# An LSTM with a residual on one core: the early steps rescheduled, one fp32 step fewer, the pair scheme from step 24, and a new order inside h's product

## The chip, the cores and the metric

The kernel runs on one core of one Trainium2 chip. The metric is the device time of one execution in microseconds (us). Three runs of the kernel before gave 671.57, 672.95 and 673.27 us; their median is 672.95 us. The trace comes from one further, profiled execution.

## The reference, cut to what matters

```python
xz = jnp.einsum('ntd,dk->ntk', x, Wx) + b        # x: 32 x 128 x 512, Wx: 512 x 2048
def step(carry, xz_t):                           # 128 steps, one after the other
    prev_h, prev_c = carry                       # 32 x 512 each
    z = xz_t + prev_h @ Wh                       # Wh: 512 x 2048
    ai, af, ao, ag = jnp.split(z, 4, axis=1)
    i, f, o, g = sigmoid(ai), sigmoid(af), sigmoid(ao), tanh(ag)
    next_c = f * prev_c + i * g
    next_h = o * jnp.tanh(next_c)
    return ((next_h, next_c), next_h)
_, hs = jax.lax.scan(step, (h0, zeros), jnp.swapaxes(xz, 0, 1))
return x + jnp.swapaxes(hs, 0, 1)
```

## The kernel before

**Layout.** The batch has 32 rows, so the result z of one step, 32 x 2048, is laid out as four strips (NS = 4) of 32 partitions, each with 512 columns: the gates i, f, o, g of a quarter of the hidden units. The contraction over 512 has KC = 4 parts of 128. `product_kc` (lines 222 to 226) issues the four matmuls of one such part, one a strip, 128x512 each; the prediction calls this a chunk. z has six buffers (U = 6), one bank of PSUM each, used in turn by step number.

**Number formats.** Steps below N32 = 7 use fp32 operands for h and for x (w32, hT, x_all). Later steps use fp16 with a split: w = w_hi + w_lo, h = hT_hi + hT_lo, and three products of four chunks each (hi x hi, hi x lo, lo x hi), so XU = 12 chunks for x and 12 for h. The splits need common scales, powers of two that come from the largest mean magnitude of each operand: ScalarE or VectorE makes the means (`x_mean`, `w_magn`), GpSimd reduces over the partitions, VectorE works out the scales in `weight_scale` and `common_scales`. A z that sums scaled products starts from a bias that is scaled by s_both (`seed`). ScalarE makes w_hi of Wh, x_hi and the hi halves of the pair operands, VectorE makes the rest (`split_lo`, `split_x`, `xa_rest`, `t_rest`).

**Two ways to do x.** From step 7 to TS - 1 = 27 x is done directly, 12 chunks a step, up to AHEAD = 5 steps ahead of h. From step TS = 28 on, x is done for two steps together by a scheme of seven block products of 256 columns in place of eight (`even_block`, `odd_block`; `block_product` issues four matmuls of 128x256 per unit). Each step of it then issues 84 such matmuls. It needs sums of blocks of Wx (`t_sum` by VectorE, in place in w32; their hi and lo halves by `t_half` on ScalarE and `t_rest` on VectorE) and sums of x (`x_sums`, `xa_hi_*`, `xa_rest`), and copies between banks (`after_even`, `after_odd`). The pair products start two pairs ahead: TensorE issues the first at steps 24 and 25.

**Order of the work.** Each engine has a program of its own; semaphores tie them together, and the order within each is written by hand. Steps 0 to 29 are straight-line code, steps 30 to 119 a loop of fifteen passes of six steps, steps 120 to 127 straight-line code again. In each step TensorE issues h's product (`h_part`, lines 255 ff.) and then x's product for a later step. After h's last matmul ScalarE computes the gates, VectorE the cell in two halves (`cell`), turns c and o by 32x32 blocks, ScalarE takes tanh of the turned c in two halves, and VectorE multiplies it with the turned o into hT_hi, which releases TensorE. In `cell` both halves of o are turned before that multiplication. VectorE then makes hT and hT_lo and the output y.

The early extra work is placed by step number in each engine's list: for VectorE wx_hi and four pieces of wx_lo come before step 0, three more in step 0, wh's scale in step 0, the scales for x and the last piece in step 1, wh_lo in steps 2 to 5, Wx's block sums in steps 6 to 11, 14 and 15, their lo parts in steps 16 to 23. For ScalarE, three means of x come in step 0 ahead of the seed, wh_hi in steps 1 to 4, two means of x a step in steps 5 to 10 and one in step 11, the hi parts of the block sums in steps 15 to 22. TensorE's x chunks are 12 a step below step LAG = 8, then 11.

At the very start TensorE writes zeros to each bank of z with fp16 matmuls, 13 groups of four for the last bank (OPEN = 13), 18 groups in all.

## Time and profile before

| what | value |
|---|---|
| median of three runs | 672.95 us |
| the profiled execution | 673.82 us |
| its span, first to last instruction | 672.0 us |
| TensorE (PE) busy | 654.9 us (97%) |
| VectorE (DVE) busy | 521.3 us (78%) |
| ScalarE (ACT) busy | 416.0 us (62%) |
| mean granted TensorE clock | 0.999 |
| DMA | 8.9, 9.7 and 7.0 tenths busy in the first three slices of 16.8 us, then near 0 |

A matmul's record reaches beyond the start of the next matmul, since they are pipelined; so TensorE can show as busy through a short stall, and the distance between starts is what counts. All times are in us from the start of the span. An x48 behind a row means 48 instructions merged.

### The profile page before, as it was taken

The page shows a single profiled execution, that of the slowest core. Times are in us where ns is not written, and L with a number is a line of the kernel's source. Part 1 is how long each engine was busy: PE and PEld are TensorE (multiplying, and loading weights), DVE is VectorE, ACT ScalarE, POOL GpSimd, SP SyncE. Part 2 cuts the span into 40 slices and gives each one's busy share as a digit, 9 for nine tenths or more (in the row PEclk, how much of TensorE's full clock was granted, in tenths as well). Part 3 has the DMA queues.
Part 4 walks back from the last instruction along what each step waited for, and adds up shares of the span by engine and source line. Part 5 has one row for each costly group of instructions (what it writes and reads, how often), then busy time and mean ns, then how long its engine had stood idle before and what let it go on. Part 6 is the DMA issues. An engine that isn't in the chain of part 4 may idle for free.

```text
span 672.0 us, 38500 instructions
## 1 busy us (share of the span) xinstructions
PE 654.9 (97%) x15736; PEld 425.7 (63%) x15736; DVE 521.3 (78%) x2449; ACT 416.0 (62%) x1464; POOL 1.9 (0%) x8
## 2 busy tenths in 40 slices
PE   7989999999999999999999999999999999999994
PEld 2323444444667777776777777777777767777762
DVE  3977787788787878778787878878787877878764
ACT  2575895775666666566666656666665656666552
POOL 0000000000000000000000000000000000000000
PEclk9999999999999999999999999999999999999999
DMA  8970000000000000000000000000000000000000
GB/s 326 414 290 10 18 10 19 18 12 18 20 12 20 16 16 8 16 16 11 12 16 16 8 16 16 15 8 16 16 8 16 16 16 8 16 16 8 18 19 17
DMA packets 13154, 26.20 MB, mean 39 GB/s; under 512 B 1456, under 2 KB 9904, under 8 KB 12080
## 3 DMA queue, kind: packets, MB, share of 16 engines
q1 hardware_dynamic: 13104, 25.50, 10.1%
q8 instruction: 36, 0.59, 0.4%
q14 instruction: 14, 0.11, 0.1%
HBM read 17.10 MB, written 8.39 MB: 38 GB/s over the span
## 4 chain that ended last, share of the span: by engine, by line
PE 87%; DVE 8%; DMA 2%; ACT 2%; issue 1%; SPq 0%; POOL 0%; ACTq 0%; DVEq 0%
PE z L224 53%; PE z L266 33%; DMA wx<-in_wx 2%; DVE wx_lo L589 1%; DVE c L633 1%; DVE wx_hi L769 1%; DVE wh_lo L589 1%; ACT wh_hi L498 1%; DVE ig L627 1%; DVE c L622 1%; ACT ifo L391 0%; DVE wx_magn L762 0%; DVE cT L638 0%; DVE oT L652 0%; ACT z L405 0%
## 5 line engine op out<-in xcount | busy, mean ns | idle before, releaser
L391 ACT ACTIVATE ifo<-z 128x128 f32<-128x128 f32 x256 | 71.8, 281 | 189.3 <-PE z L224 186.9
L266 PE MATMUL z<-wh,wx 128*32 128x256 f16 x4800 | 148.8, 273 | 0.0
L622 DVE TENSOR_TENSOR c<-ifo,c 128x64 f32<-128x64 f32 x256 | 57.6, 225 | 103.8 <-ACT ifo L391 103.4
L266 PEld LDWEIGHTS z<-wh,wx 128*32 128x32 f16 x4800 | 131.1, 97 | 10.7
L224 PE MATMUL z<-wh_hi,hT_hi 128*32 128x512 f16 x1936 | 126.2, 380 | 5.5 <-DVE hT_hi L675 5.5
L224 PE MATMUL z<-wh_lo,hT_hi 128*32 128x512 f16 x1936 | 125.9, 379 | 0.0
L224 PE MATMUL z<-wh_hi,hT_lo 128*32 128x512 f16 x1936 | 125.9, 379 | 0.0
L266 PE MATMUL z<-wx_hi,wx 128*32 128x256 f16 x2400 | 112.1, 273 | 0.0
L402 ACT ACTIVATE tanhcT<-cT 128x64 f32<-128x64 f32 x256 | 65.8, 257 | 39.8 <-DVE cT L638 34.7
L224 PEld LDWEIGHTS z<-wh_hi,hT_lo 128*32 128x32 f16 x1936 | 53.7, 97 | 50.7
L224 PEld LDWEIGHTS z<-wh_lo,hT_hi 128*32 128x32 f16 x1936 | 53.7, 97 | 50.7
L224 PEld LDWEIGHTS z<-wh_hi,hT_hi 128*32 128x32 f16 x1936 | 43.3, 95 | 47.5 <-DVE hT_hi L675 30.1
L266 PEld LDWEIGHTS z<-wx_hi,wx 128*32 128x32 f16 x2400 | 66.3, 97 | 10.9
L266 PE MATMUL z<-wx_lo,wx 128*32 128x256 f16 x1200 | 68.3, 273 | 0.0
L392 ACT ACTIVATE g<-z 128x64 f32<-128x64 f32 x256 | 59.3, 232 | 0.0
L675 DVE TENSOR_TENSOR hT_hi<-tanhcT,oT 128x64 f16<-128x64 f32 x242 | 49.3, 204 | 10.9
L633 DVE TENSOR_TENSOR c<-c,ig 128x64 f32<-128x64 f32 x256 | 57.6, 225 | 0.0
L638 DVE STREAM_TRANSPOSE cT<-c 128x64 f32<-128x64 f32 x256 | 56.4, 220 | 0.3
L627 DVE TENSOR_TENSOR ig<-ifo,g 128x64 f32<-128x64 f32 x256 | 55.9, 218 | 0.0
L398 ACT ACTIVATE ifo<-ifo,scl 128x128 f32<-128x128 f32 x121 | 48.6, 402 | 3.9
L660 DVE SCALAR_TENSOR_TENSOR y<-hT,scl,x_all 128x128 f32<-128x128 f32 x121 | 41.9, 347 | 0.3 <-issue 0.2
L679 DVE TENSOR_TENSOR hT_lo<-hT,hT_hi 128x128 f16<-128x128 f32 x121 | 35.4, 292 | 6.6 <-DVE hT L676 0.3
(79 smaller groups left out, 790.4 us busy)
## 6 DMA issues: line engine op xcount, KB each, us to landing
out_y<-y SPq DMA_DIRECT2D x64, 128.0 KB, 1.7
x_all<-in_xT SPq DMA_DIRECT2D x15, 512.0 KB, 15.9
wx<-in_wx SPq DMA_DIRECT2D x4, 1024.0 KB, 11.6
wh<-in_wh SPq DMA_DIRECT2D x4, 1024.0 KB, 18.8
x_all<-in_xT SPq DMA_DIRECT2D x1, 320.0 KB, 3.1
bias_raw<-in_bias SPq DMA_DIRECT2D x1, 256.0 KB, 2.8
x_all<-in_xT SPq DMA_DIRECT2D x1, 192.0 KB, 21.6
hT<-in_h0T SPq DMA_DIRECT2D x1, 64.0 KB, 15.1
```

What stands on the lines that cost most here:

```text
L224: mm = pe.matmul(z[u][j * B:(j + 1) * B, :], stationary[:, cols + kc * B:cols + (kc + 1) * B], moving[:, kc * W + j * G:kc * W + (j + 1) * ...
L266: mm = pe.matmul(z[u][j * B:(j + 1) * B, part * H2:(part + 1) * H2], a[:, first + i * B:first + (i + 1) * B], b(i, j), start=False, stop=True,
L391: nc.scalar.activation(ifo_if[:, :, s], z_if[:, :, s], ACT.Sigmoid, scale=unscale).then_inc(if_ready, 1)
L392: nc.scalar.activation(g[:, s], z[u][:, 3 * HS + s.start:3 * HS + s.stop], ACT.Tanh, scale=unscale).then_inc(g_ready, 1)
L398: nc.scalar.activation(ifo[:, 2 * HS:3 * HS], ifo[:, 2 * HS:3 * HS], ACT.Copy, scale=scale).then_inc(os_ready, 1)
L402: nc.scalar.activation(tanhcT[:, s], cT[:, s], ACT.Tanh).then_inc(tanhc_ready, 1)
L622: nc.vector.tensor_tensor(c[:, s], ifo[:, HS + s.start:HS + s.stop], c[:, s], ALU.mult).then_inc(fc_ready, 1)
L627: nc.vector.tensor_tensor(ig[:, halves[k]], ifo[:, halves[k]], g[:, halves[k]], ALU.mult).then_inc(ig_ready, 1)
L633: nc.vector.tensor_tensor(c[:, halves[k]], c[:, halves[k]], ig[:, halves[k]], ALU.add).then_inc(c_ready, 1)
L638: nc.vector.transpose(cT[:, halves[k]], c[:, halves[k]]).then_inc(cT_ready, 1)
L660: nc.vector.scalar_tensor_tensor(out=y[:, u, :], in0=hT[:, :], scalar=unscale, in1=x_all[:, bass.ds(t * XC, XC)], op0=ALU.mult, op1=ALU.ad ...
L675: nc.vector.tensor_tensor(hT_hi[:, s], tanhcT[:, s], oT[:, s], ALU.mult).then_inc(hi_ready, 1)
```

## The change

- N32 goes from 7 to 6: step 6 does h in fp16. Its x product stays in fp32 (NX32 = 7); ScalarE multiplies that bank of z by s_both in step 4 (`rescale`), and TensorE waits for it ahead of h's product.
- TS goes from 28 to 24: four steps of direct x products are replaced by pair products, which TensorE now begins at step 20. What prepares them moves four steps or so ahead: block sums in VectorE's steps 5 to 12, hi parts in ScalarE's 12 to 19, lo parts in VectorE's 13 to 20.
- x's chunks follow a list of due counts, X_DUE: 12 a step up to step 5, 10.42 on average in steps 6 to 19, 7 in step 20, 4 in step 21.
- The early lists of VectorE and ScalarE are reordered: three wx_lo pieces before step 0, wh's maximum in step 0, seeds ahead of means and of wh_hi pieces, wh_lo by step 4. Fewer tiny operations make the scales.
- The parts of step 7's x product are done in another order, hi x hi, lo x hi, hi x lo, with a wait for each two pieces of wx_lo.
- `h_part` takes the first half of h with both halves of the weights (4 chunks) before it waits for the second half of h.
- VectorE turns the second half of o between the two halves of hT_hi.
- The opening has one fp16 group a bank and then three groups of fp32 zero matmuls of 384 columns.

```diff
-    TS = 28
+    TS = 24
-    N32 = 7
+    N32 = 6
+    NX32 = 7
-    LAG = 8
-    OPEN = 13
+    X_DUE = [XU * (t + AHEAD + 1) for t in range(N32)]
+    X_DUE += [X_DUE[-1] + 1042 * (t - N32 + 1) // 100 for t in range(N32, TS - 4)]
+    X_DUE += [X_DUE[-1] + 7, XU * TS]
+    OPEN = 3
+    ZC = U * XC // 2
...
             def h_part(t, u, k):
-                for kc in range(KC):
-                    if kc % 2 == 0:
-                        pe.wait_ge(hi_ready, 2 * (t - N32) + kc // 2 + 1)
-                    if kc == 0 and k is not None:
+                for half in range(2):
+                    pe.wait_ge(hi_ready, 2 * (t - N32) + half + 1)
+                    if half == 0 and k is not None:
                         pe.wait_ge(c22_added, k)
-                    product_kc(u, hT_hi, w_hi[1], 0, kc, False)
-                product(u, hT_hi, w_lo[1], 0, False)
+                    for w in (w_hi[1], w_lo[1]):
+                        for kc in (2 * half, 2 * half + 1):
+                            product_kc(u, hT_hi, w, 0, kc, False)
...
-                for k in range(OPEN if i == U - 1 else 1):
-                    for j in range(NS):
-                        mm = pe.matmul(z[i][j * B:(j + 1) * B, :], zeros[:, 0:B], zeros[:, 0:G], start=True, stop=True)
+                for j in range(NS):
+                    mm = pe.matmul(z[i][j * B:(j + 1) * B, :], zeros[:, 0:B], zeros[:, 0:G], start=True, stop=True)
+                if i == U - 1:
+                    for k in range(OPEN):
+                        for j in range(NS):
+                            mm = pe.matmul(z[i][j * B:(j + 1) * B, 0:ZC], zeros32[:, 0:B], zeros32[:, 0:ZC],
+                                           start=False, stop=True, skip_group_check=True)
...
-                    for i in range(XU if t < LAG else XU - 1 if t < TS - 4 else XU // 3):
-                        if done < XU * min(TS, t + AHEAD + 1):
-                            x_part(done // XU, done // XU % U, done % XU, 1)
-                            done += 1
+                    while t < TS - 2 and done < X_DUE[t]:
+                        x_part(done // XU, done // XU % U, done % XU, 1)
+                        done += 1
...
+            def rescale(i):
+                act.wait_ge(x_whole, i + 1)
+                u = (N32 + i) % U
+                nc.scalar.activation(z[u][:, :], z[u][:, :], ACT.Copy, scale=s_both[0]).then_inc(rescaled, 1)
...
             def scaled_h(t):
                 for k, s in enumerate(halves):
                     dve.wait_ge(tanhc_ready, 2 * t + k + 1)
                     dve.wait_ge(oT_ready, 2 * t + k + 1)
                     nc.vector.tensor_tensor(hT_hi[:, s], tanhcT[:, s], oT[:, s], ALU.mult).then_inc(hi_ready, 1)
+                    if k == 0:
+                        turn_o(1)
...
                 if t == 0:
+                    dve.wait_ge(wh_magn_ready, KC)
+                    nc.vector.tensor_reduce(most[:, 1:2], w_magn[1][:, :], AX.X, ALU.max).then_inc(most_ready, 1)
+                    split_lo(0, 3)
                     weight_scale(1)
-                    for p in range(4, 7):
-                        split_lo(0, p)
+                    split_lo(0, 4)
+                    split_lo(0, 5)
+                elif t == 1:
                     x_most(0)
-                elif t == 1:
+                    split_lo(0, 6)
                     common_scales(0)
-                    split_x(N32, 1, N32 % U, 0)
+                    split_x(NX32, 1, NX32 % U, 0)
                     split_lo(0, 7)
...
-                elif 6 <= t < 12:
-                    t_sum(t - 6)
-                elif t == 12:
+                elif 5 <= t < 13:
+                    t_sum(t - 5)
+                elif 13 <= t < 21:
+                    t_rest(t - 13)
+                if t == 12:
+                    pair_bias()
                     x_most(1)
```

## Rows read from the trace of the kernel before

**Rows 1.** Page, busy time of the engines.
```profile
PE 654.9 (97%) x15736; PEld 425.7 (63%) x15736; DVE 521.3 (78%) x2449; ACT 416.0 (62%) x1464; POOL 1.9 (0%) x8
```
**Rows 2.** Chain of waits, steady stage: start, length, engine and line, count.
```profile
199.82 2.59 PE z L224 x48
202.41 2.29 PE z L266 x84
...
224.24 2.64 PE z L224 x48
```
**Rows 3.** TensorE's timeline, early: start, length, what, idle before and releaser.
```profile
26.73 3.64 PE L224 MATMUL z<-wh,hT 128*32 128x512 f32 x32
30.16 3.64 PE L224 MATMUL z<-wx,x_all 128*32 128x512 f32 x32
...
46.21 1.05 PE L224 MATMUL z<-wx_hi,x_hi 128*32 128x512 f16 x16 [1.06 <-DVE wx_lo L589]
47.07 1.05 PE L224 MATMUL z<-wx_lo,x_hi 128*32 128x512 f16 x16
...
74.79 1.05 PE L224 MATMUL z<-wh_hi,hT_hi 128*32 128x512 f16 x16
```
**Rows 4.** Timelines of VectorE and ScalarE, steps 0 to 2.
```profile
32.41 0.22 DVE L622 TENSOR_TENSOR c<-ifo,c 128x64 f32<-128x64 f32 x1
...
37.44 0.58 ACT L405 ACTIVATE z<-bias_raw 128x512 f32<-128x512 f32 x1
...
44.83 1.28 DVE L589 SCALAR_TENSOR_TENSOR wx_lo<-wx,scl,wx_hi 128x1024 f16<-128x1024 f32 x1
```
**Rows 5.** TensorE's timeline, h of steps 25 and 26.
```profile
165.18 1.05 PE L224 MATMUL z<-wh_hi,hT_hi 128*32 128x512 f16 x16 [0.63 <-DVE hT_hi L675]
...
170.11 1.05 PE L224 MATMUL z<-wh_hi,hT_hi 128*32 128x512 f16 x16 [0.52 <-DVE hT_hi L675]
```
**Rows 6.** Timeline of all engines, the recurrence from step 26 to 27.
```profile
173.01 0.28 ACT L391 ACTIVATE ifo<-z 128x128 f32<-128x128 f32 x1 [1.34 <-PE z L224]
...
174.33 0.26 ACT L402 ACTIVATE tanhcT<-cT 128x64 f32<-128x64 f32 x1
...
174.68 0.20 DVE L654 STREAM_TRANSPOSE oT<-ifo 128x64 f32<-128x64 f32 x1
...
174.80 0.50 DVE L675 TENSOR_TENSOR hT_hi<-tanhcT,oT 128x64 f16<-128x64 f32 x2
...
175.04 0.61 PE L224 MATMUL z<-wh_hi,hT_hi 128*32 128x512 f16 x8
```
**Rows 7.** TensorE's timeline, h of steps 125 and 126.
```profile
654.51 1.05 PE L224 MATMUL z<-wh_hi,hT_hi 128*32 128x512 f16 x16 [0.45 <-DVE hT_hi L675]
...
659.36 1.05 PE L224 MATMUL z<-wh_hi,hT_hi 128*32 128x512 f16 x16 [1.43 <-DVE hT_hi L675]
```
**Rows 8.** Groups by line and shape: busy us, mean ns, idle before.
```profile
L419 ACT ACTIVATE z<-z 128x256 f32<-128x256 f32 x50 | 18.3, 366 | 0.0
...
L405 ACT ACTIVATE z<-bias_raw,scl 128x512 f32<-128x512 f32 x21 | 14.2, 674 | 0.3 <-DVE scl L607 0.3
...
L702 DVE SCALAR_TENSOR_TENSOR wh<-wx,scl,wh 128x1024 f16<-128x1024 f32 x8 | 10.2, 1278 | 0.0
```
**Rows 9.** ScalarE's timeline, first gates of steps 8 and 9.
```profile
82.86 0.28 ACT L391 ACTIVATE ifo<-z 128x128 f32<-128x128 f32 x1 [0.21 <-PE z L224]
...
88.03 0.26 ACT L391 ACTIVATE ifo<-z 128x128 f32<-128x128 f32 x1
```
**Rows 10.** VectorE's timeline, first cell operation of steps 19 and 20.
```profile
138.61 0.23 DVE L622 TENSOR_TENSOR c<-ifo,c 128x64 f32<-128x64 f32 x1 [0.48 <-ACT ifo L391]
...
143.64 0.22 DVE L622 TENSOR_TENSOR c<-ifo,c 128x64 f32<-128x64 f32 x1
```
**Rows 11.** TensorE's timeline of the opening; then line 314's durations (min/median/max).
```profile
9.57 17.37 PE L224 MATMUL z<-wx,x_all 128*32 128x512 f32 x160 [2.33 <-issue]
...
L314 PE MATMUL z<-x_hi x72: 379/478/635, 1.3 to 6.9; 128*32 128x512 f16 x72
```

More of the change, by code:

```diff
@@ L76, in lstm_residual_kernel @@
         zeros = x_hi
+        zeros32 = x_hi[:, :].bitcast(fp32)
         bias_raw = sb("bias_raw", [P, G])
@@ L101, in lstm_residual_kernel @@
         inv_w = [scl[:, 2:3], scl[:, 3:4]]
[L103 to L104 removed]
+        s_both, x_scale, h_scale, z_unscale, h_unscale = (
+            [scl[:, 6 + 5 * r + i:7 + 5 * r + i] for r in range(2)] for i in range(5))
+        x_and_h_scale = [scl[:, 7 + 5 * r:9 + 5 * r] for r in range(2)]
+        x_share, h_share = scl[:, 4:5], scl[:, 5:6]
         h0_loaded = sem("h0_loaded")
@@ L133, in lstm_residual_kernel @@
         seeded = sem("seeded")
+        x_whole = sem("x_whole")
+        rescaled = sem("rescaled")
         z_done = sem("z_done")
@@ L326, in _ @@
             pe.wait_ge(h0_loaded, 16)
-            done = XU * N32
+            done = XU * NX32
             for t in range(LOOP0 * U):
@@ L450, in x_half, with wh_half @@
                                      scale=x_scale[r]).then_inc(xs_hi, 1)
+            def wh_half(first, end):
+                for p in range(first, end):
+                    s = slice(p * PIECE, (p + 1) * PIECE)
+                    nc.scalar.activation(w_hi[1][:, s], w32[1][:, s], ACT.Copy,
+                                         scale=w_scale[1]).then_inc(w_hi_ready[1], 1)
+            def rescale(i):
+                act.wait_ge(x_whole, i + 1)
+                u = (N32 + i) % U
+                nc.scalar.activation(z[u][:, :], z[u][:, :], ACT.Copy, scale=s_both[0]).then_inc(rescaled, 1)
             def t_half(i, piece):
@@ L454, in t_half @@
                 src = wx_block(*((0, 1), (0, 0), (1, 1), (1, 0))[i], piece)
+                act.wait_ge(t_summed, 4 * piece + i + 1)
                 nc.scalar.activation(t_hi[i][:, s].rearrange("p (j c) -> p j c", j=NS), src, ACT.Copy,
@@ L488, in _ @@
                 act.wait_ge(o_ready, t + 1)
-                if t == 0:
-                    for n in range(NXA):
-                        x_mean(n)
+                if t == 1:
                     act.wait_ge(wh_magn_ready, KC)
-                if 1 <= t < 5:
-                    if t == 1:
-                        act.wait_ge(w_scale_ready, 2)
-                    for p in range(2 * t - 2, 2 * t):
-                        s = slice(p * PIECE, (p + 1) * PIECE)
-                        nc.scalar.activation(w_hi[1][:, s], w32[1][:, s], ACT.Copy,
-                                             scale=w_scale[1]).then_inc(w_hi_ready[1], 1)
-                if t + U < N32:
+                    act.wait_ge(w_scale_ready, 2)
+                    wh_half(0, 2)
+                    act.wait_ge(scales_ready, 1)
+                    x_half(NX32, 1, 0)
+                elif t >= 2 and t % C == 0 and t + U < TS:
+                    r = 0 if t + U < NA else 1
+                    act.wait_ge(scales_ready, r + 1)
+                    x_half(t + U, C, r)
+                if t + U < NX32:
                     seed(t % U, 1.0)
@@ L506, in _ @@
                     seed(t % U, s_both[r])
-                if t == 1:
-                    x_half(N32, 1, 0)
-                elif t >= 2 and t % C == 0 and t + U < TS:
-                    x_half(t + U, C, 0 if t + U < NA else 1)
+                if t == 0:
+                    for n in range(NXA):
+                        x_mean(n)
+                elif t == 2:
+                    wh_half(2, 4)
+                elif t == 3:
+                    wh_half(4, 7)
+                elif t == 4:
+                    wh_half(7, 8)
+                    for i in range(NX32 - N32):
+                        rescale(i)
                 if 5 <= t < 12:
@@ L513, in _ @@
                         x_mean(n)
-                if 15 <= t < 23:
-                    i, piece = (t - 15) % 4, (t - 15) // 4
-                    act.wait_ge(t_summed, 8)
-                    t_half(i, piece)
+                if 12 <= t < 20:
+                    t_half((t - 12) % 4, (t - 12) // 4)
                 k = t // C + 2 - Q0
@@ L531, in _ @@
                         seed_pair(t % U)
+                    if k + 2 == 0:
+                        act.wait_ge(scales_ready, 2)
+                        act.wait_ge(t_lo_ready, 4)
                     if k + 2 >= 0:
@@ L650, in cell, with turn_o @@
                     dve.wait_ge(os_ready, t - N32 + 2)
-                src = ifo[:, 2 * HS:3 * HS]
-                nc.vector.transpose(oT[:, halves[0]], src[:, halves[0]]).then_inc(oT_ready, 1)
+                turn_o(0)
                 turn(1)
-                nc.vector.transpose(oT[:, halves[1]], src[:, halves[1]]).then_inc(oT_ready, 1)
+            def turn_o(k):
+                nc.vector.transpose(oT[:, halves[k]],
+                                    ifo[:, 2 * HS + halves[k].start:2 * HS + halves[k].stop]).then_inc(oT_ready, 1)
             def output(t, it, u, unscale):
```

58 lines of the change are left out of this document (31 added, 27 removed).

## The prediction

> **What bounds the kernel now.** I read the page first: TensorE is busy 654.9 of 672.0 us, so time is TensorE's work plus its stalls [rows 1]. The chain of waits shows the steady stage. From step 26 on, every step is 48 matmuls of h (2.59 us) and 84 of the pair scheme (2.29 us), 4.885 us; the first step inside each loop pass costs about 0.045 more, 15 times [rows 2]. That stage fills 480 us and neither term of it is touched, so the change must earn its time ahead of step 26, in the small waits, and at the end.
>
> The waits of TensorE name few stalls, but matmul records overlap, so a stall under 0.16 us hides in them. I therefore count starts in TensorE's timeline. An fp32 product of four chunks (a chunk is one product_kc, 4 matmuls) takes 3.44 to 3.46 us (26.73 to 30.16); an fp16 pass over four chunks takes 0.862, so 0.2155 a chunk [rows 3]. From h of step 0 (26.73) to h of step 26 (170.11) are 143.38 us. The work in it: 9 fp32 products 31.1, nineteen fp16 h parts 49.2, 252 x chunks 54.3, and 21 pair units (4 matmuls of 256 columns, 2.29/21 = 0.109 each) 2.29; in all 136.95. So TensorE stood for 6.4 us: about 4.0 before step 7 (74.79) and 2.4 after it.
>
> **Who is late.** Step 0: VectorE begins the cell at 32.41, though ScalarE's gates stood at 30.65, because four wx_lo pieces come first; ScalarE seeds z at 37.44 behind three means of x. The x product behind h2 waits until 46.21 for VectorE's last wx_lo piece, begun at 44.83; h of steps 4 and 6 wait 0.37 and 1.10 on a cell behind wh_lo pieces [rows 3, 4]. Later, step 16 starts its gates late, at 123.33, behind a T half that waited on VectorE's sum (h17 0.17 late), and steps 24 and 25 have too little to put under the recurrence (stalls 0.63 and 0.52) [rows 5].
>
> The recurrence itself: gates at 173.01, hT_hi at 174.80, h at 175.04, 2.03 us; h to the next gates 2.82 to 2.89 [rows 6]. Its floor is thus 4.85 to 4.92 a step, against 4.885 of work: steps 25 to 30 run at 4.93, the recurrence's pace, the loop at 4.885. At the end only the recurrence is left, 4.85 [rows 7].
>
> **Work taken out of TensorE.** h of step 6 in fp16: 3.46 - 2.59 = -0.87. Pairs from step 24: 48 x chunks go (-10.34), four steps of pair work come (+9.18): -1.16. Sum -2.03 us.
>
> **The early plan, followed step by step** (starts of TensorE's h):
> - Before step 0 VectorE has one piece (1.22) and one reduction fewer, one tiny op (0.19) more: cell at 31.4 instead of 32.4, h1 at 33.65 instead of 34.12 (x5 hides the rest). The seed ahead of the means clears the 0.31 stall: h2 at 40.55 (41.53). The all-reduce for wh now runs after cell 0, 0.36 on POOL, under piece 3.
> - VectorE in step 0: reduction, piece 3, scale (0.93), pieces 4 and 5, free at 38.3; cell 1 is 0.7 late, h2 could start at 39.9, so x6 covers it. Step 1: piece 6, six scale ops of 0.18 instead of ten, done at 42.9; x_hi, then the seed to 44.05; TensorE is there at 44.0: 0.1 lost. The wx_lo part of step 7 is now third, needed by 46.5, ready 44.9. h3 at 46.7 (48.79); hT is ready at 46.6, little margin.
> - Steps 3 to 5: 12 chunks after each h (6.05 a step): h4 52.8, h5 58.85, h6 64.9. The last wh_lo piece lands at 63.1, hT_hi at about 64.7. The rescale of step 6's sum is not in the trace: bounds are the 128x256 z copy, 0.37, and the 128x512 seed, 0.67 [rows 8]; I take 0.67. ScalarE is through with it at 61.3, 1.2 ahead of gates 5: nothing at either bound. If ScalarE fell behind, it would cost h6 its lateness one for one.
> - h7: two means push gates 6 to 67.8, so h7 at 69.8 (74.79). That is -5.0, but 2 chunks (0.43) are put off.
>
> The added waits: TensorE's on rescaled and on pieces of wx_lo hold everything behind them in its queue, both met above. t_half's wait on t_summed holds the next gates, but sums now come in steps 5 to 12, halves from 12, so it is met by steps; the wait on t_lo_ready before the first pair operand is met in step 16, needed in 17.
>
> **Steps 7 to 21.** New fill is 10 or 11 chunks, average 10.42. Even steps up to 10 hold two means and x_hi, and ScalarE needs 5.17 for them (82.86 to 88.03) whatever TensorE does [rows 9]; the odd ones now run at the recurrence, about 4.8 (4.91). Gates 12 come at 97.65 (103.03), 0.85 of stall in 25.0 us.
>
> From 12 on VectorE is packed: cell to y 2.77, T sum 1.22, T rest 1.20, x_lo 0.41, xa_lo 0.8, x sums 0.75. Step 19 held 5.03 without x sums [rows 10, 8]. Now: step 12 4.9, step 13 2.77+1.20+1.15 = 5.1, steps 18 and 20 4.8, step 19 5.03+0.75 = 5.8. The recurrence, 4.75, carries each excess over into the next h: about 0.3 at step 15 and 1.0 at step 21. Bounds: nothing, if the ops pack into VectorE's gaps, and 2.0, if x sums wait on ScalarE too; I take 1.35. Steps 20 and 21 now fill 2.16 and 2.50 us, so the two stalls of rows 5 go. h22 lands at 97.65 - 2.85 + 48.45 of work + 1.35 = 144.6; h26 four pair steps later at 164.2, against 170.11: **-5.95** (2.03 work, 3.9 stalls).
>
> **The small waits.** oT's second half no longer stands ahead of hT_hi: of its slot, 174.68 to 174.80, 0.12 us leaves the recurrence; the bounds are 0 (tanh was late anyway) and 0.14. The first tanh half ends at 174.59, before hT_hi could start at 174.68, so I take 0.12. hT_hi's second half is set by ScalarE's second tanh (ends 175.05) in either order, and TensorE asks for it after four chunks (0.86) instead of two (0.43): no cost. Then steps 26 to 30 run at 4.885: -0.18 [rows 2]. In the loop, TensorE's own work sets the pace: nothing in 90 steps. At the end three steps shorten by 0.12: -0.36 [rows 7].
>
> **Opening.** 12 groups of fp16 zero matmuls become 3 fp32 ones of 384 columns. The old ones end at 7.24 and TensorE waits until 9.57 for wx [rows 11]. A new group costs 4 x 0.75 x 0.2155 = 0.65 at full clock, up to 1.3 at half: the end is 6.4 to 7.8, before 9.57: nothing. The granted clock reads 1.00 throughout, yet the first zero matmuls last up to 635 ns against 379 for the last: 18 groups in 5.7 us are 8 or 9 at 0.431, as at 1.2 GHz, so some 3.7 us, and the rest at 0.2155, as at 2.4. After the 2.33 us of idleness TensorE ran at full speed at once (160 records in 17.37 us) [rows 11]. The Trainium skill (TensorE: Matmul & The Clock Gate, Part 1) holds that the throttled state is the default, that activity releases it and idleness brings it back. The trace agrees with the first half; by this rule a longer idle stretch, here 3.1 us, might put the first x products back to half speed, while by the row nothing is lost.
>
> **Sum.** -5.95 - 0.18 - 0.36 = -6.5. Against the profiled execution, 673.82 (span 672.0 and 1.8 around it), that is 667.3. It ran 0.87 above the median of the runs; from the median 672.95 I forecast **666.5 us** (-1.0%).
>
> **Rivals.**
> 1. VectorE packs better (chance 0.12): steps 13 to 20 cost nothing, and perhaps the 0.045 at each loop pass goes, too. For it: x sums are short ops; against it: step 19 was already full at 5.03. 664.5 to 665.2.
> 2. The clock falls in the opening's longer gap (0.12). The first stretch at half speed, 3.7 us, would come again and cost half of itself: +1.85, 668.3. For: 3.1 us idle is more than the 2.33 that was harmless. Against: that is all that speaks for it.
> 3. The early plan misses by a little (0.12): cell 2, cell 5 or h6 has margins of 0.1 to 0.2 us, and a 1.22 piece late puts 1 to 2 us back: 667.7 to 668.7.
> 4. The stalls only move (0.06): VectorE and ScalarE set steps 0 to 21 as before, and only the work and the end are gained: 672.95 - 2.03 - 0.36 = 670.6.
> 5. Slower (0.03): in the loop the slack between hT_hi ready and TensorE asking is small (half 0 lands some 0.03 us before the fill ends). If the new order made hT_hi's first half later, by a wait of VectorE on its own transpose, each of the 97 steps would pay. It decides against the change from 6.5/97 = 0.07 us a step on; at 0.1 the time is 676. Against: the transpose now stands behind it.
>
> **How the numbers follow.** My case has 0.55, with its own range 665.3 to 668.0 (VectorE's packing 0 to 2.0 around 1.35). The range of 8 in 10 takes in rivals 1 to 3: 664.6 to 669.2. A difference within 0.3% (2.0 us) can't be told from no change here. Faster by more: 0.55 + 0.12 + 0.12 + 0.12 and half of rival 4, 0.94; within: 0.04; slower: 0.02.
>
> **What the changed profile would show.** h7 near 69.8, h12 near 94.8, h22 near 144.6, h31 near 188.6; no stall on wx_lo or on z's seed; VectorE without a gap in steps 12 to 20, a stall on hT_hi near step 21; pair steps of 4.88 outside the loop, too; first x products of 0.59 us a record. I am wrong if h7 is past 71.5, if the first x product records are longer, or if loop steps exceed 4.89.

## The result, and the profile after

The changed kernel takes 669.47 us (median of 8 runs, 668.51 to 670.81) against 673.01 for the kernel before beside it (8 runs, 671.16 to 673.87): ratio 0.9954, 95% interval 0.9942 to 0.9967. It is 3.5 us faster, not 6.5, and just outside the forecast range, whose upper end was 669.2. The profiled execution has a span of 668.0 us.

TensorE's timeline, h and x products at the places of [rows 3] and [rows 11]:

```profile
9.19 17.37 PE L234 MATMUL z<-wx,x_all 128*32 128x512 f32 x160 [1.75 <-issue]
26.36 3.64 PE L234 MATMUL z<-wh,hT 128*32 128x512 f32 x32
...
44.22 1.05 PE L234 MATMUL z<-wx_hi,x_hi 128*32 128x512 f16 x16 [0.49 <-ACT z L422]
...
64.97 0.62 PE L234 MATMUL z<-wh_hi,hT_hi 128*32 128x512 f16 x8
...
69.86 0.62 PE L234 MATMUL z<-wh_hi,hT_hi 128*32 128x512 f16 x8
...
75.40 0.61 PE L234 MATMUL z<-wh_hi,hT_hi 128*32 128x512 f16 x8 [0.60 <-DVE hT_hi L715]
...
141.29 0.62 PE L234 MATMUL z<-wh_hi,hT_hi 128*32 128x512 f16 x8 [0.67 <-DVE hT_hi L715]
```

h1 here means the start of TensorE's h product of step 1, and so on. h1 and h2 come 0.4 ahead of the forecast, since the x product starts at 9.19 and not at 9.57; the 0.49 lost on ScalarE's seed uses that up, and h6 is at 64.97 (64.9 forecast), h7 at 69.86 (69.8). After that it slips: 0.60 at step 8 and 0.67 at step 21 on VectorE's hT_hi. The waits of TensorE, by what released them:

```profile
PE z L234 <- DVE hT_hi L715: 6.3, 9, 2.1
PE z L234 <- issue: 1.8, 1, 1.8
PE z L324 <- DVE x_hi L601: 1.3, 1, 1.3
PE z L234 <- ACT z L422: 0.5, 1, 0.5
```

Totals, counts and the longest, in us. The waits on wx_lo and hT are gone; hT_hi is what is left, and it grew.

The timeline of VectorE and ScalarE in the recurrence from step 26 to 27, in place of [rows 6]:

```profile
170.38 0.26 ACT L419 ACTIVATE tanhcT<-cT 128x64 f32<-128x64 f32 x1
170.44 0.24 DVE L691 STREAM_TRANSPOSE oT<-ifo 128x64 f32<-128x64 f32 x1
170.60 0.20 DVE L674 STREAM_TRANSPOSE cT<-c 128x64 f32<-128x64 f32 x1
170.78 0.23 DVE L715 TENSOR_TENSOR hT_hi<-tanhcT,oT 128x64 f16<-128x64 f32 x1
...
170.92 0.24 DVE L691 STREAM_TRANSPOSE oT<-ifo 128x64 f32<-128x64 f32 x1
...
171.06 0.61 PE L234 MATMUL z<-wh_hi,hT_hi 128*32 128x512 f16 x8
171.26 0.23 DVE L715 TENSOR_TENSOR hT_hi<-tanhcT,oT 128x64 f16<-128x64 f32 x1
```

From the gates (169.05) to h (171.06) it is 2.01 us, where [rows 6] have 2.03. The first half of hT_hi follows 0.14 behind the end of its tanh (170.64) and 0.10 behind the end of oT's first half (170.68). So the slot that the moved transpose left, 0.12, isn't gained whole: hT_hi starts 0.40 behind the start of tanh (170.38 to 170.78) where [rows 6] have 0.47, 0.07 earlier, and TensorE starts 0.28 behind hT_hi in place of 0.24, which leaves 0.03. It is the transpose and not tanh that sets the 0.40: ahead of h24 the tanh begins 0.07 later than in other steps, and hT_hi keeps its distance of 0.28 to h. The second half comes 0.48 after the first, behind oT's second half, which ends at 171.16.

Because the start of the x product moves from profile to profile, I compare from h of step 0 to h of step 127. Each column is one profile, in us; "again" is the kernel before profiled a second time, "all" the last kernel below.

| stretch | before | again | forecast | after | all |
|---|---|---|---|---|---|
| h0 to h7 | 48.06 | 46.65 | 43.07 | 43.50 | 43.23 |
| h7 to h12 | 25.34 | 25.35 | 25.0 | 25.73 | 25.27 |
| h12 to h22 | 50.21 | 50.22 | 49.8 | 50.88 | 49.85 |
| h22 to h31 | 44.42 | 44.45 | 44.0 | 44.45 | 44.15 |
| h31 to h127 | 469.64 | 469.68 | 469.28 | 469.32 | 469.11 |
| sum | 637.67 | 636.35 | 631.15 | 633.88 | 631.61 |

VectorE's timeline, first cell operation of steps 13 and 14, 19 and 20, and what lies in front of the latter in each pair:

```profile
103.73 0.21 DVE L658 TENSOR_TENSOR c<-ifo,c 128x64 f32<-128x64 f32 x1
...
107.81 0.15 DVE L613 TENSOR_SCALAR pow<-most_all 128x1 f32<-128x1 f32 x1
...
109.10 0.22 DVE L658 TENSOR_TENSOR c<-ifo,c 128x64 f32<-128x64 f32 x1
...
133.99 0.23 DVE L658 TENSOR_TENSOR c<-ifo,c 128x64 f32<-128x64 f32 x1
...
138.09 0.42 DVE L799 TENSOR_TENSOR wx<-bias_raw 128x256 f32<-128x256 f32 x1
138.54 0.35 DVE L800 TENSOR_SCALAR wx<-wx,scl 128x256 f32<-128x256 f32 x1
138.93 0.23 DVE L756 TENSOR_TENSOR wx<-x_all 128x64 f32<-128x64 f32 x1
...
139.61 0.22 DVE L658 TENSOR_TENSOR c<-ifo,c 128x64 f32<-128x64 f32 x1
```

Step 13 takes VectorE 5.37 us and step 19 5.62, without a gap. Six tiny scale operations (107.81 to 109.10) and the pair bias (138.09 to 138.93) stand in front of the next cell.

A third thing, of which the rows of before show nothing, stands in steps 1, 7 and 18, among others. I call it a standstill:

```profile
38.95 0.25 DVE L691 STREAM_TRANSPOSE oT<-ifo 128x64 f32<-128x64 f32 x1 [0.26 <-issue]
...
73.61 0.23 DVE L658 TENSOR_TENSOR c<-ifo,c 128x64 f32<-128x64 f32 x1
74.17 0.23 DVE L669 TENSOR_TENSOR c<-c,ig 128x64 f32<-128x64 f32 x1 [0.34 <-DVE c L658]
...
129.30 0.23 DVE L669 TENSOR_TENSOR c<-c,ig 128x64 f32<-128x64 f32 x1
129.69 0.22 DVE L663 TENSOR_TENSOR ig<-ifo,g 128x64 f32<-128x64 f32 x1 [0.16 <-issue]
```

Between the instructions of steps 7 and 18 0.14 to 0.18 us pass in other steps, here 0.56 and 0.39, for no semaphore. The one of step 1 delays the scales, and with them most of the seed that TensorE waits for at 44.22. In step 28 such a standstill leads the chain of waits into step 29's h:

```profile
179.85 0.16 issue
180.02 0.23 DVE ig L663
180.24 0.06 DVE cT L674
180.30 0.04 issue
180.35 0.23 DVE c L669
...
181.11 2.77 PE z L234 x48
```

### The profile page after: what moved, and what is told of

Read it like the earlier page. It is cut to its first block, busy times and chain, and to the rows that moved or that the text cites. A ratio compares the mean times of both kernels' runs of the same rounds, so it can differ in the third digit from the quotient of the medians.

```text
span 668.0 us, 38757 instructions
## 1 busy us (share of the span) xinstructions
PE 653.1 (98%) x15872; PEld 432.3 (65%) x15872; DVE 541.3 (81%) x2461; ACT 418.9 (63%) x1474; POOL 3.6 (1%) x8
## 4 chain that ended last, share of the span: by engine, by line
PE 87%; DVE 7%; ACT 3%; issue 2%; POOL 0%; DVEq 0%; ACTq 0%
PE z L234 52%; PE z L278 35%; ACT x_abs L495 2%; DVE c L669 1%; DVE ig L663 1%; DVE c L658 1%; DVE oT L691 1%; ACT ifo L408 1%; DVE wh L744 1%; DVE hT_hi L715 1%; PE z L329 1%; PE z L324 0%; ACT z L422 0%; POOL most_all L905 0%; DVE cT L674 0%
## 5 line engine op out<-in xcount | busy, mean ns | idle before, releaser
L234 PE MATMUL z<-wh_hi,hT_hi 128*32 128x512 f16 x1952 | 148.8, 380 | 6.4 <-DVE hT_hi L715 6.3
L278 PE MATMUL z<-wh,wx 128*32 128x256 f16 x4992 | 154.7, 273 | 0.0
L234 PE MATMUL z<-wh_lo,hT_hi 128*32 128x512 f16 x1952 | 148.5, 379 | 0.0
L278 PEld LDWEIGHTS z<-wh,wx 128*32 128x32 f16 x4992 | 136.2, 97 | 11.2
L278 PE MATMUL z<-wx_hi,wx 128*32 128x256 f16 x2496 | 116.5, 273 | 0.0
L234 PEld LDWEIGHTS z<-wh_hi,hT_hi 128*32 128x32 f16 x1952 | 46.3, 96 | 46.2 <-DVE hT_hi L715 14.5
L278 PEld LDWEIGHTS z<-wx_hi,wx 128*32 128x32 f16 x2496 | 68.7, 97 | 11.4
L278 PE MATMUL z<-wx_lo,wx 128*32 128x256 f16 x1248 | 71.0, 273 | 0.0
L715 DVE TENSOR_TENSOR hT_hi<-tanhcT,oT 128x64 f16<-128x64 f32 x244 | 55.1, 226 | 12.7
L691 DVE STREAM_TRANSPOSE oT<-ifo 128x64 f32<-128x64 f32 x256 | 61.0, 238 | 0.5 <-issue 0.5
```

The costliest lines, as they stand in the source:

```text
L234: mm = pe.matmul(z[u][j * B:(j + 1) * B, :], stationary[:, cols + kc * B:cols + (kc + 1) * B], moving[:, kc * W + j * G:kc * W + (j + 1) * ...
L278: mm = pe.matmul(z[u][j * B:(j + 1) * B, part * H2:(part + 1) * H2], a[:, first + i * B:first + (i + 1) * B], b(i, j), start=False, stop=True,
L691: nc.vector.transpose(oT[:, halves[k]], ifo[:, 2 * HS + halves[k].start:2 * HS + halves[k].stop]).then_inc(oT_ready, 1)
L715: nc.vector.tensor_tensor(hT_hi[:, s], tanhcT[:, s], oT[:, s], ALU.mult).then_inc(hi_ready, 1)
```

## The experiments

"Period" is the distance from one h of TensorE to the next; "stretch" that from h of step 0 to h of step 127, 633.88 in the changed kernel. A stretch is read from one profile, and it carries the standstills, which move with VectorE's code; periods tell more than its sum. Three of the kernels (the one before once more, the busy end, the repairs together) ran on another chip, where the kernel before beside them took 673.93, so their ratios compare better than their times.

**The old order of oT.**

```diff
                 turn_o(0)
                 turn(1)
+                turn_o(1)
...
                     nc.vector.tensor_tensor(hT_hi[:, s], tanhcT[:, s], oT[:, s], ALU.mult).then_inc(hi_ready, 1)
-                    if k == 0:
-                        turn_o(1)
```

> The changed kernel with one thing taken back: both halves of o are turned ahead of the first half of hT_hi, as before. By the sum of the prediction (the recurrence 0.12 us shorter wherever TensorE waits for hT_hi, in about 20 of the steps 6 to 30 and three at the end) taking it back costs 2 to 2.8 us: 671.5 to 672.3. Theory T1, formed on the trace of the changed kernel: the recurrence was shortened by only 0.02 to 0.05, and VectorE's step got 0.14 longer (2.91 in place of 2.77 from the first cell operation to the end of y), so that taking it back costs 0.4 to 1.0 in the steps that wait and gives back 0.3 to 0.5 in the packed steps 13 to 20: 669.2 to 670.3, hT_hi's second half 0.27 after the first, and y ends 2.77 after the cell begins.

670.00 us (ratio to before 0.997, 0.9953 to 0.9986), stretch 634.59: taking it back costs 0.7, a third of what my sum says. Where TensorE waits the period goes from 4.90 to 4.93; where VectorE is packed it falls (step 14 from 5.33 to 5.21, step 20 from 5.61 to 5.47), because VectorE has no wait on its own transpose: from the first cell operation to y its step takes 2.43, with the new order 2.57. Two moved standstills are in the 0.7, -0.25 in the period of step 2 and +0.37 in that of step 125, so the periods are the safer reading. Its timeline has the two halves of hT_hi as one pair again:

```profile
169.26 0.24 DVE L692 STREAM_TRANSPOSE oT<-ifo 128x64 f32<-128x64 f32 x1
169.55 0.20 DVE L692 STREAM_TRANSPOSE oT<-ifo 128x64 f32<-128x64 f32 x1
169.66 0.26 ACT L419 ACTIVATE tanhcT<-cT 128x64 f32<-128x64 f32 x1 [0.20 <-DVE cT L674]
169.68 0.50 DVE L714 TENSOR_TENSOR hT_hi<-tanhcT,oT 128x64 f16<-128x64 f32 x2
...
654.76 0.36 DVE L714 TENSOR_TENSOR hT_hi<-tanhcT,oT 128x64 f16<-128x64 f32 x2 [0.26 <-ACT tanhcT L419]
```

The last line is the standstill of VectorE's step 125, here in front of hT_hi. The changed kernel has it behind the first half, where TensorE doesn't wait for it:

```profile
655.50 0.24 DVE L691 STREAM_TRANSPOSE oT<-ifo 128x64 f32<-128x64 f32 x1 [0.22 <-issue]
```

**The old order inside h's product.**

```diff
-                for half in range(2):
-                    pe.wait_ge(hi_ready, 2 * (t - N32) + half + 1)
-                    if half == 0 and k is not None:
+                for kc in range(KC):
+                    if kc % 2 == 0:
+                        pe.wait_ge(hi_ready, 2 * (t - N32) + kc // 2 + 1)
+                    if kc == 0 and k is not None:
                         pe.wait_ge(c22_added, k)
-                    for w in (w_hi[1], w_lo[1]):
-                        for kc in (2 * half, 2 * half + 1):
-                            product_kc(u, hT_hi, w, 0, kc, False)
+                    product_kc(u, hT_hi, w_hi[1], 0, kc, False)
+                product(u, hT_hi, w_lo[1], 0, False)
```

> The changed kernel with the old order inside h's product: all of w_hi (first half of h, then second half) and only then w_lo, so that TensorE asks for the second half of h after two chunks, 0.43 us, not after four, 0.86. By the prediction the order costs and gives nothing: 669.5 +- 0.3. Theory T1: the second half of hT_hi now lands 0.49 to 0.53 us after the first, since VectorE turns the second half of o between them; asked for after 0.43 it stalls TensorE by 0.06 to 0.10 in each step in which TensorE waits for the first half (about 20) and in none of the loop: 1 to 2 us slower, 670.5 to 671.5, and steps 22 to 27 at 4.96 to 5.00 in place of 4.90.

672.55 us (ratio to before 0.9995, 0.998 to 1.0009), stretch 635.54, 1.66 longer; periods of steps 22, 24 to 27 are 4.95 to 4.96. TensorE's timeline shows the stall inside the product as a longer first pass (1.10, and 0.92 to the next start, not 0.87):

```profile
169.86 1.10 PE L234 MATMUL z<-wh_hi,hT_hi 128*32 128x512 f16 x16
170.78 1.04 PE L234 MATMUL z<-wh_lo,hT_hi 128*32 128x512 f16 x16
...
655.37 0.61 PE L234 MATMUL z<-wh_hi,hT_hi 128*32 128x512 f16 x8 [0.18 <-DVE hT_hi L715]
```

So the two new orders belong together: the late second transpose delays the second half of hT_hi, and the new product order hides that. Of the 1.66, 1.0 is 0.05 in each of 19 steps; 0.36 lies in step 126, where the standstill at 655.50 comes on top and is no longer hidden (the last line); 0.18 lies in step 2, ahead of the first fp16 h, where this order plays no part. The medians say 3 us, but nine of these 12 runs have a mean granted clock under 0.998 (the end of the kernel, below); the other three have a median of 670.57, against 669.43 for seven such runs of the changed kernel.

**The two new orders on the kernel before.** The same two edits, applied to the kernel before and nothing else.

> The kernel before with the two new orders alone: the second half of o turned between the two halves of hT_hi, and the first half of h taken with both halves of the weights. The prediction's step has the recurrence 0.12 us shorter: steps 8 to 30 of before stand at the recurrence in most cases (4.97 and 4.93), so some 20 steps give 2 us or more, and the end 0.36: from h of step 0 to h of step 127 637.7 - 2.4 = 635.3. Theory T1 has 0.02 to 0.05 a step in those, 636.7 to 637.3, and the tail at 4.82 in place of 4.85.

671.07 us (ratio 0.9987, 0.9973 to 1.0001), stretch 635.43. That number meets the 635.3 of my sum, but by luck: against the first profile of before it is -2.2, of which -1.35 lies ahead of step 7, where h is fp32 and the new product order isn't used. The steady parts say what the orders do: steps 24 to 29 4.90 in place of 4.93, the end 4.82 in place of 4.85, h31 to h127 469.04 in place of 469.64, 0.03 of it in the first step of each loop pass. That leaves the first steps of the profile of before to explain.

**The kernel before once more.**

> The kernel before, unchanged, profiled once more. In its first profile VectorE's third reduction of wx starts at 15.99, behind a wait of 1.73 us for the transfer of wx, against 14.0 to 14.6 in the profile of the changed kernel and of the kernel before with the new orders. Theory T2: that late transfer was chance, put VectorE's cell of step 0 back by 1.4 us, and filled the first steps with stalls that most executions do not have: now the third reduction starts 4.9 to 5.1 after the first, the cell of step 0 some 4.3 us after h of step 0, not 5.7, and the stretch from h of step 0 to h of step 127 is 636.2 to 636.6, not 637.7. Rival: it lies in the kernel, and 637.5 to 637.9 comes again.

673.21 us (8 runs; ratio 0.9998, 0.9978 to 1.0017), stretch 636.35. VectorE's timeline of the first profile (its reductions of wx), then of the second:

```profile
9.58 4.68 DVE L762 TENSOR_REDUCE wx_magn<-wx 128x1 f32<-128x2048 f32 x2 [8.18 <-DMA wx<-in_wx]
15.99 2.29 DVE L762 TENSOR_REDUCE wx_magn<-wx 128x1 f32<-128x2048 f32 x1 [1.73 <-DMA wx<-in_wx]
```

```profile
9.38 4.66 DVE L762 TENSOR_REDUCE wx_magn<-wx 128x1 f32<-128x2048 f32 x2 [7.97 <-DMA wx<-in_wx]
14.29 2.29 DVE L762 TENSOR_REDUCE wx_magn<-wx 128x1 f32<-128x2048 f32 x1 [0.26 <-DMA wx<-in_wx]
...
30.66 0.21 DVE L622 TENSOR_TENSOR c<-ifo,c 128x64 f32<-128x64 f32 x1
```

In the first profile the third part of wx landed 1.5 us late, counted from the first. Everything behind it on VectorE moved: the cell of step 0 began at 32.41 [rows 4], 5.68 after h of step 0, and not 4.13. In the second profile TensorE reaches h1 6.86 after h0, as in the changed kernel (26.36 to 33.22). The first profile is the only one of the thirteen in which h1 comes later than 6.87 behind h0; the profile of the two orders on the kernel before has 6.87 too, so it isn't the other chip. So 1.3 us of the stalls that I counted as curable were one execution's late transfer. With this, the two orders gain 636.35 - 635.43 = 0.9 us in the kernel before, moved standstills included.

**VectorE's short operations spread.**

```diff
                 power(2 + r)
+                common_rest(r)
+
+            def common_rest(r):
...
+                if t == TS - 3:
+                    link(nc.vector.tensor_scalar(bias_d[:, :], bias_d[:, :], s_both[1], None, ALU.mult))
...
                 if t == 12:
-                    pair_bias()
                     x_most(1)
                 elif t == 13:
-                    common_scales(1)
-                elif t == 19:
-                    pair_bias_change()
+                    pair_bias()
+                    power(3)
+                elif t == 15:
+                    common_rest(1)
+                elif t == 16:
+                    dve.wait_ge(t_lo_ready, 4)
+                    link(nc.vector.tensor_tensor(bias_d[:, :], bias_raw[:, H2:G], bias_raw[:, 0:H2], ALU.subtract))
```

> The changed kernel with VectorE's short operations spread over its steps: pair_bias and the first two scale operations of the second scaling in step 13, the other scale operations in step 15 instead of step 13, the subtraction of the pair bias in step 16 and its scaling in step 21, instead of both in step 19 beside the first x sums. Theory T1: the two stalls of TensorE that follow VectorE's packed steps 13 (5.37 us) and 19 (5.62) cost 0.35 and 0.65; spread, both go: h of step 14 to h of step 15 4.95 in place of 5.33, step 20 5.0 in place of 5.61, 1.0 us faster, 668.5. Rival: the packed steps only hide another limit (ScalarE's halves of the block sums, or the recurrence at 4.9), and the time moves by less than 0.3: 669.2 to 669.5. The prediction had these two stalls at 0.3 and 1.0.

668.99 us (ratio 0.9952, 0.9934 to 0.997), stretch 632.26, 1.62 shorter. Period 14 is 4.96 (5.33) and period 20 4.91 (5.61): the two stalls were VectorE's, 1.07 us together. The rest is that standstills left cell: period 28 4.90 (5.15), period 18 4.90 (5.14).

**The code moved.**

```diff
             nc.vector.memset(c[:, :], 0.0).then_inc(c_zeroed, 1)
+            for i in range(16):
+                nc.vector.memset(scl[:, 16:24].bitcast(fp16)[:, i:i + 1], 0.0)
```

> The changed kernel with 16 writes to unused columns at VectorE's start, which only move VectorE's code by 16 instructions. Theory: the standstills of 0.25 us inside cell in steps 7, 18, 28, 32 and 36 (5 steps apart or so) belong to places in the code, as if the next part of it had to be fetched; moved by 16 instructions they fall elsewhere in a step, on instructions that TensorE does not wait for, or at least not at the same instruction: the periods of TensorE's steps 28 and 36 go from 5.15 and 5.08 to 4.90, and the stretch from h of step 0 to h of step 127 from 633.9 to 633.0 or so. Rival: they belong to the work of those steps (a transfer of y, a port shared with another engine): then they stay at the same instruction and the time stays within 0.2.

668.7 us (ratio 0.9953, 0.9938 to 0.9969), stretch 632.28, 1.60 shorter for 16 writes that do nothing. Periods: step 7 5.08 (5.54), 18 4.89 (5.14), 28 4.90 (5.15), 32 4.88 (5.07), and the wait on ScalarE's seed at h2's x product is gone. The standstill of step 28 stands in VectorE's timeline before hT of step 27 now, behind both halves of hT_hi, where TensorE doesn't wait for it:

```profile
174.27 0.23 DVE L717 TENSOR_TENSOR hT_hi<-tanhcT,oT 128x64 f16<-128x64 f32 x1
174.66 0.29 DVE L720 TENSOR_TENSOR hT<-tanhcT,oT 128x128 f32<-128x128 f32 x1 [0.17 <-issue]
```

So they belong to places in the code, not to the work of a step. Counting all records of VectorE, those that its sequencer handles included, says where: in the changed kernel they stand in front of number 64 (step 1), 192 (step 7), 448 (18), 576 (23), 704 (28), 832 (32) and 960 (35), always a multiple of 128 apart. The kernel with the 16 writes has them at 704 and 960 as well, but other instructions have these numbers there, and the kernel before has them at 64, 448 and 832. Number 960 lies in the first pass of the loop; in steps 37 to 119, where its passes repeat code that has run, every period is 4.88 to 4.90. Behind the loop the standstill of VectorE's step 125 has number 1088, if the loop is counted once. The Trainium skill (Advanced Engine Details and Errata, ISA Cache) gives an engine's instruction cache, outside TensorE, two lines of 256 instructions each. Standstills that go by instruction number and stay away from repeated code fit a fetch of code, but in this trace they come every 128 records and not every 256, and nothing here shows the fetch itself.

**The pair scheme four steps later.**

```diff
-    TS = 24
+    TS = 28
...
-    X_DUE += [X_DUE[-1] + 1042 * (t - N32 + 1) // 100 for t in range(N32, TS - 4)]
+    X_DUE += [X_DUE[-1] + 1073 * (t - N32 + 1) // 100 for t in range(N32, TS - 4)]
```

> The changed kernel with direct x products kept to step 27 (TS = 28, the pair scheme four steps later, x's due counts 10.73 a step), everything else as changed. The prediction has the earlier pair scheme at -1.16 us of work, and further small stalls filled in the steps 20 to 25: taking it back costs 1.2 or more, 670.6 to 671.2. Theory T1: TensorE hardly waits for its own work in steps 12 to 22, but for the recurrence at 4.90 and VectorE's packed steps; with the pair scheme's first sums moved out of step 19 a stall of 0.65 goes, so taking it back costs 0.4 to 0.8: 669.8 to 670.3.

668.36 us (6 runs; ratio 0.9947, 0.9932 to 0.9963), stretch 632.80: 1.08 *shorter* than with the early pair scheme, so both my sum and my theory had the wrong sign. Period 20 is 4.96 in place of 5.61, since no pair bias and no sums of x meet in step 19, period 28 4.90 in place of 5.15. About 0.3 of the 1.08 is standstills that moved (steps 25, 28, 32, 36 and 126); 0.65 is step 20, and 0.2 is step 21, where TensorE's own work is 5.18 with the first pair products and 4.97 without. The 1.16 us of matmuls that the early pair scheme saves are not to be seen, because TensorE's work is hardly the bound in steps 12 to 26. With VectorE's list spread, the early pair scheme is at 632.26, 0.5 ahead of this, which moved standstills could make up alone.

**Seven fp32 steps.**

```diff
-    N32 = 6
+    N32 = 7
```

> The changed kernel with seven fp32 steps of h (N32 = 7, as before) and no rescale of z. Prediction: h of step 6 in fp32 costs 3.46 - 2.59 = 0.87 and h7 comes that much later, 634.7 to 634.8 from h of step 0 to h of step 127. Rival: VectorE and ScalarE, not TensorE, set steps 6 to 12 (ScalarE 5.2 in the even ones), and h12 comes less than 0.4 later: 634.0 to 634.3.

669.87 us (6 runs; ratio 0.9963, 0.9949 to 0.9977), stretch 634.98, 1.10 longer. X_DUE is made from N32, so this kernel also does two x chunks (0.43) ahead of h7 that the changed kernel does later. h7 comes 1.06 later, of which the work of the fp32 product is 0.87; at h12 0.43 is left, since its steps 7 to 12 miss the standstill of step 7, and at h22 0.18. The other 0.9 of the 1.10 come behind h22, where standstills stand in other places (periods 23 and 28 5.16 and 5.25). So the 0.87 of work is there in step 6, but what it is worth at the end isn't shown: the stretch is made up of standstills by then, and the medians don't separate the two kernels.

**Fewer chunks early, more later.**

```diff
-    X_DUE = [XU * (t + AHEAD + 1) for t in range(N32)]
-    X_DUE += [X_DUE[-1] + 1042 * (t - N32 + 1) // 100 for t in range(N32, TS - 4)]
+    X_DUE = [72, 84, 95, 105, 115, 125]
+    X_DUE += [X_DUE[-1] + 1086 * (t - N32 + 1) // 100 for t in range(N32, TS - 4)]
```

> The changed kernel with x's chunks due otherwise: 10 or 11 behind each h in steps 1 to 5 instead of 12, 10.86 on average in steps 6 to 19 instead of 10.42. Theory T1: in steps 1 to 5 TensorE's own work sets the pace (6.05 a step), so five or six chunks less there bring h7 about 1.0 earlier, 43.5 after h of step 0 and not 43.5 + 0; from step 7 on TensorE stands 0.1 to 0.2 in most steps and takes half a chunk more (0.1) at little cost: the stretch from h of step 0 to h of step 127 becomes 633.0 to 633.4. Rival: VectorE and ScalarE set steps 1 to 6 too (the pieces of wh_lo, the means), so that less fill there only turns into waits, and the stretch stays at 633.9 or gets longer by the fill added later.

669.75 us (ratio 0.9965, 0.9946 to 0.9985), stretch 633.95: nothing. Steps 3 and 4 become shorter (5.72 and 5.94 in place of 6.04 and 6.02), and at h of step 6 TensorE waits:

```profile
64.16 0.61 PE L234 MATMUL z<-wh_hi,hT_hi 128*32 128x512 f16 x8 [0.63 <-DVE hT_hi L715]
```

VectorE has no gap from 50.08 to there, so its pieces of wh_lo need the time that TensorE's x chunks took; the early plan of the change has both full, and my theory of it was wrong.

**TensorE busy at the end.**

```diff
                     odd_block(t // C + 2 - Q0, t % U, begin, go_on)
+                for i in range({125: 5, 126: 8}.get(t, 0)):
+                    for j in range(NS):
+                        pe.matmul(z[3][j * B:(j + 1) * B, :], w_hi[0][:, 0:B], w_hi[0][:, 0:G], start=True, stop=True)
```

> The changed kernel with matmuls that nobody reads in TensorE's idle time at the end: 20 of 128x512 behind h of step 125 (1.08 us of the 1.4 idle), 32 behind h of step 126 (1.72 of 2.1). In two of the profiles so far the granted clock falls to 0.5 in h of the last step, behind the idle stretches of 1.4 and 2.1 us, and runs of a mean granted clock of 0.996 are 1.4 to 3 us longer than runs of 0.998 and more, in every kernel, that of before too. Theory: with TensorE busy there the clock does not fall, no run has a mean clock under 0.998, and the median comes to 669.2 with a spread of under 2 us. Rival: the clock falls whatever TensorE does, or the mean follows from another place: the two groups stay; or the added matmuls delay the last two steps: 0.2 to 0.5 longer in all runs.

669.57 us (ratio 0.995, 0.9931 to 0.9969), stretch 633.88. Three of 12 runs still have a mean clock under 0.998 and take 671.5 to 673.2, the other nine 668.1 to 670.0. So the added matmuls cost nothing, and they don't remove these runs: my theory, that this idle time brings the clock down and work in it prevents that, isn't borne out, though 0.33 and 0.40 us of idle time are left. Where the clock falls in those three no profile shows.

**The repairs together.** VectorE's list spread, the 16 writes, the busy end.

> The changed kernel with the three repairs together: VectorE's short operations spread (step 13 to 21), its code moved by 16 instructions, and TensorE kept busy at the end. If they add up: the stretch from h of step 0 to h of step 127 is 631.2 to 632.0 (633.9 - 1.6 - 0.6 or more; part of the first two is the same standstills), and the time 666.3 to 667.3, with no group of runs at a lower clock. Rival: moving the code in the spread version brings a standstill onto instructions that TensorE waits for, and 632.3 to 633 stays.

667.88 us (6 runs, 667.15 to 669.64; ratio to before 0.9924, 0.99 to 0.9947), stretch 631.61. The stretch is as expected, the time 0.6 above the expectation, and two of the six runs still have a mean clock under 0.998. It is the fastest, 2.3 us of stretch below the changed kernel, and 0.5 from the stretch that I had forecast for the change itself. One standstill is left in a period (step 36, 5.08).

## Why the prediction was wrong, step by step

The forecast takes 6.5 us off. Against the second profile of before, the stretch became 636.35 - 633.88 = 2.5 us shorter. The missing 4.0 are the 1.3 of the late transfer and 2.7 of the table: 0.4 to h7, 0.7 to h12, 1.1 to h22, 0.5 to h31. The term that failed is the 3.9 us of stalls within the -5.95 up to h26: that stretch went from 142.0 to 139.8, 2.2 us, little more than the work taken out. Of the three signs of being wrong that I had named, h7 and the first records were as forecast, and loop steps are clearly above 4.89 only in steps 32 and 36; steps 7 to 22, where most went wrong, had no sign.

- **The count of stalls (failed).** "TensorE stood for 6.4 us: about 4.0 before step 7" was true of that execution. I noted that it ran 0.87 above the median and still took the whole gain off the median. [rows 4] showed VectorE's cell 1.76 us behind the gates; I put that down to four wx_lo pieces, and never asked why the pieces began where they did.
- **The early plan (right, but for the seed).** h3 to h7 came within 0.11 us of their forecast. The seed of z was 0.49 late where I had 0.1; the earlier start of the x product paid for it. Most of the 0.4 to h7 is the standstill of step 1: with the code moved, period 2 is 6.36 in place of 6.72. The rescale of z cost nothing: ScalarE took 0.64 us for it and was idle 1.45 us before the gates of step 5.
- **Steps 7 to 12 (failed, +0.7).** "The odd ones now run at the recurrence, about 4.8": counted between ScalarE's first gates, as the forecast counts, steps 7, 9 and 11 take 5.26, 4.88 and 4.90, where before had 5.17, 4.91 and 4.91. The 5.26 holds the standstill of step 7 (4.88 with the code moved; 0.46 in TensorE's period). The recurrence is 4.88 to 4.90, not 4.8, so the gain that I had in each odd step wasn't there, and step 10 took 5.24 in place of 5.17.
- **Steps 12 to 22 (failed, +1.1).** The packed steps of VectorE cost 1.07 by experiment against the 1.35 that I took; the 2.77 for cell to y in them had left out the 0.14 that the new order of oT adds to each. The standstill of step 18 added 0.25. What failed most is the term beside it, "48.45 of work": a step with 10 chunks has 22 x 0.2155 = 4.74 us of work and took 4.90, in steps 12, 16 and 19, since the recurrence is 4.90, not 4.75. Only the steps with 11 chunks (4.97) run at their work. I had the floor at 4.85 to 4.92 in [rows 6] and took 0.12 off it.
- **The shorter recurrence (mis-sized).** Named at 0.12 with bounds of 0 to 0.14; it is 0.02 to 0.03. The last three steps gained 0.18 (4.82, 4.84, 4.90 against 4.85, 4.85, 5.04), not 0.36, and 0.10 of that is a standstill that before had in step 126; in the straight pair steps standstills of 0.25 and 0.09 took back what 0.03 a step gave. h31 to h127 meets the forecast (469.32 for 469.28) by luck: the first steps of the loop passes gave 0.03 each where I had nothing, the standstills of before in steps 120 and 126 went, and two new ones in steps 32 and 36 cost 0.34. Rival 5's wait, VectorE on its own transpose, is real: it takes back 0.05 of the 0.12, and the longer way from the start of hT_hi to h another 0.04, but not more than that.
- **h's product order "no cost" (right as a pair, but the reason failed).** I had hT_hi's second half set by ScalarE's second tanh in either order; it is set by oT's second half, and comes 0.48 behind the first and not 0.28. Without the new product order that costs 0.05 in each of 19 steps and 0.36 in step 126.
- **Pairs from step 24, -1.16 (failed).** With VectorE as it is, going back to step 28 shortens the stretch by 1.1, of which 0.65 is the packed step 20. The work went from an engine that had slack to one that had none.
- **One fp32 step fewer, -0.87 (open).** The work is there in step 6; at h22 0.18 of the difference was left, and what the experiment shows behind that is standstills.
- **Opening.** The zero matmuls end at 7.44, inside 6.4 to 7.8, and the first x products run at full speed, 0.59 us a record. Rival 2 did not come, but it was hardly tried: TensorE was idle for 1.75 us here, and for 2.9 at most in the thirteen profiles (in the kernel with the short operations spread, first records 0.59 too), not for 3.1. Rival 3 (667.7 to 668.7) is nearest in price, but its margins held: h3 to h6 were in time. Rival 4 (670.6) says that VectorE and ScalarE go on setting the steps; that is true of steps 7 to 21, not of those before.

## What to carry to other kernels

Before counting the stalls of a profile as curable, look at where its loads landed, and take a second profile or the stretch behind the first load: a transfer 1.5 us late looks exactly like a badly ordered list. Cutting work from an engine gains only down to the next floor, so write down the floor of every step (work, recurrence, the packed engine) and add the largest, not the smallest that changed. Where an engine's stalls move with its code, a few idle instructions are worth a try.

## What the runs showed of the hardware

**Standstills by code position.** 0.15 to 0.38 us each on VectorE, for no semaphore, in front of every 128th record or some multiple of it, in the same numbers in every profile, and none in the loop once its code has run; moving the code took 1.6 us off the stretch.

**The clock at the end.** In two of the profiles the granted clock fell in h of the last step, behind 1.4 or 1.5 and 2.1 us in which TensorE stood. TensorE's timeline of the kernel with the code moved, h of steps 126 and 127:

```profile
652.85 0.61 PE L234 MATMUL z<-wh_hi,hT_hi 128*32 128x512 f16 x8 [1.40 <-DVE hT_hi L717]
...
657.75 0.88 PE L234 MATMUL z<-wh_hi,hT_hi 128*32 128x512 f16 x8 [2.13 <-DVE hT_hi L717]
658.40 1.08 PE L234 MATMUL z<-wh_lo,hT_hi 128*32 128x512 f16 x8
659.26 1.08 PE L234 MATMUL z<-wh_hi,hT_hi 128*32 128x512 f16 x8
```

Eight records in 0.86 us and not in 0.43 is 1.2 GHz in place of 2.4; the granted clock reads 0.50 from 659 to 661. The product of 48 records takes 4.46 us here and 2.77 at full pace, so it ends 1.7 us late, in the other profile 1.5. In nine other profiles with as much idle time, before's among them, that product has its full pace. The Trainium skill (TensorE: Matmul & The Clock Gate, Part 1) calls the throttled state the default to which idleness returns; these rows agree that it can come back behind idleness, and show that this idle time does not always bring it. Runs with a mean clock under 0.998 are longer in every kernel: before, beside the first four experiments, 673.4 (12 runs) against 671.8 (15). Comparing only the others gives 671.8 against 669.4 (7 runs of the changed kernel), 2.4 us, about the 2.5 of the stretches. So of the 3.5 of the medians about 1 us is a matter of how many such runs each side has: one of 8 for the changed kernel, and, by their times, some five of 8 for before. Whether the change makes them rarer is open.

**The first load.** The x product began between 7.14 and 9.68 us in the thirteen profiles, as wx landed; a median over few runs carries that, too.
